# Graph network kernel: six pieces of the copy in flight, and GpSimd's gather and scatter program of the first stage written out with a lead of eleven sets

## The edit

- `IN_FLIGHT`: six pieces of the copy are in flight in place of three, on six semaphores.
- GpSimd's program of the phase is written out for all 98 sets, without a loop. Eleven sets (44 tiles) are gathered before the first scatter; the lead then falls evenly from 11 to 5 sets, so that between two scatters there are 4 gathers and at times 3.
- Twelve buffers of gathered rows in place of four. The other engines' work on a set comes eight beats later in their loops, whose bodies now hold twelve beats; the copy of a set's columns becomes a step of its own. The weights, and the tensors of the phase's end, lie in the same twelve buffers.
- The four small gathers and the transfers into `begin` move into `node_projections`: the gathers to the start of GpSimd's program there, the transfers to the end of SyncE's.

```diff
+IN_FLIGHT = 6
...
         to, frm = k["x1_chunks"][i]
-        if i >= 3:
-            eng.wait_ge(k["x1_copied"][i % 3], 16 * (i // 3))
-        eng.dma_start(to, frm).then_inc(k["x1_copied"][i % 3], 16)
+        c = i % IN_FLIGHT
+        if i >= IN_FLIGHT:
+            eng.wait_ge(k["x1_copied"][c], 16 * (i // IN_FLIGHT))
+        eng.dma_start(to, frm).then_inc(k["x1_copied"][c], 16)
...
-    T, U = k["t"], 4
+    T, U, X = k["t"], 4, 12
     assert T % M == 0
     SETS = T // M
+    L, AHEAD, KEPT = 8, 11, 5
...
-        gidx = [ph.sb(f"gidx{q}", [P, M], I32) for q in range(U)]
-        xd = [ph.sb(f"xd{q}", [P, M, D]) for q in range(U)]
+        gidx = [ph.sb(f"gidx{q}", [P, M], I32) for q in range(X)]
+        rows_in = ph.sb("xd", [P, X, M * D])
+        xd = [rows_in[:, q, :].rearrange("p (m d) -> p m d", m=M) for q in range(X)]
+        late = [rows_in[:, 3 + q // 2, q % 2 * 512:q % 2 * 512 + 512] for q in range(10)]
...
+        ones = ph.sb("ones", [P, P])
+        counts, some, last, empty, gap = [a[:, 0:NH] for a in late[0:5]]
+        placed = [a[:, 0:NH] for a in late[5:7]]
+        totals = [a.rearrange("p (c l) -> p c l", c=NC) for a in late[7:9]]
...
+        differ = rows_in[0:k["h1"], 2, :].rearrange("p (i t) -> p i t", i=2)
...
-        gathered, added = ph.sems("gathered", U), ph.sem("added")
-        w = Weights(ph, wl, wr, w_parts, k["a1"], k["h1"])
+        gathered, added = ph.sems("gathered", X), ph.sem("added")
+        w = Weights(ph, wl, wr, w_parts, k["a1"], k["h1"], rows_in[:, 8:10, :], rows_in[:, 10, :])
...
-            sp.wait_ge(at_first_in, 16 * NC)
-            for c in range(NC):
-                n = min(P, T - c * P)
-                sp.dma_start(k["begin"][0:1, c * P:c * P + n], at_first[0:n, c:c + 1]).then_inc(begin_in, 16)
...
-            pipeline(act, SETS, U, [(5, drain), (4, normalise), (3, deviation)])
+            pipeline(act, SETS, X, [(L + 5, drain), (L + 4, normalise), (L + 3, deviation)])
...
-            pipeline(pe, SETS, U, [(1, row_of), (5, total), (3, histogram)])
+            pipeline(pe, SETS, X, [(L + 1, row_of), (L + 5, total), (L + 3, histogram)])
...
                 ins.then_inc(s["hot_ready"], 1)
 
             def stage(t):
                 wait_count(dve, gathered[t.slot], 16 * M * t.u)
                 nc.vector.tensor_copy(gidx[t.slot][:], k["ci"][:, bass.ds(M * t.n, M), 1]).then_inc(s["gidx_ready"], 1)
+
+            def stage_columns(t):
                 wait_count(dve, s["sidx_ready"], t.n - U + 1)
                 wait_count(dve, s["row_ready"], t.n - U + 1)
-                nc.vector.tensor_copy(cols[t.slot][:], k["li"][:, bass.ds(M * t.n, M), :]
+                nc.vector.tensor_copy(cols[t.slot % U][:], k["li"][:, bass.ds(M * t.n, M), :]
...
-            pipeline(dve, SETS, U, [(4, inverse), (0, stage), (3, offset), (4, shift), (2, match), (3, index), (2, hot),
-                                    (3, statistics), (3, moments)])
+            pipeline(dve, SETS, X, [(L + 4, inverse), (0, stage), (L, stage_columns), (L + 3, offset), (L + 4, shift),
+                                    (L + 2, match), (L + 3, index), (L + 2, hot), (L + 3, statistics),
+                                    (L + 3, moments)])
 
             dve.wait_ge(s["counted"], SETS)
+            dve.wait_ge(s["normed"], SETS - 6)
...
         def _(pool):
-            def gather(t):
-                pool.wait_ge(s["gidx_ready"], t.n + 1)
-                wait_count(pool, s["normed"], t.n - U + 1)
-                settle(pool, k["passed"]["pool"])
+            def gather(tile):
+                n, i = divmod(tile, M)
+                c = n % X
+                if i == 0:
+                    pool.wait_ge(s["gidx_ready"], n + 1)
+                    wait_count(pool, s["normed"], n - X + 1)
+                pool.indirect_dma_start(xd[c][:, i, :], None, x, bass.IndirectOffsetOnAxis(gidx[c][:, i:i + 1], 0),
+                                        bounds_check=k["n"] - 1).then_inc(gathered[c], 16)
+
+            def scatter(n):
+                pool.wait_ge(s["sidx_ready"], n + 1)
+                pool.wait_ge(s["sums_ready"], n + 1)
+                wait_count(pool, added, 16 * M * n)
                 for i in range(M):
-                    pool.indirect_dma_start(xd[t.slot][:, i, :], None, x,
-                                            bass.IndirectOffsetOnAxis(gidx[t.slot][:, i:i + 1], 0),
-                                            bounds_check=k["n"] - 1).then_inc(gathered[t.slot], 16)
-
-            def scatter(t):
-                if t.static and t.n == 0:
+                    pool.indirect_dma_start(x1, bass.IndirectOffsetOnAxis(sidx[n % U][:, i:i + 1], 0),
+                                            sums[n % U][:, i, :], None, bounds_check=k["n"] + M * P - 1,
+                                            compute_op=ALU.add).then_inc(added, 16)
+
+            done = 0
+            for n in range(SETS):
+                ahead = AHEAD - (AHEAD - KEPT) * n / (SETS - KEPT)
+                upto = min(T, int(M * (n + ahead)))
+                while done < upto:
+                    gather(done)
+                    done += 1
+                if n == 0:
                     for i, copied in enumerate(k["x1_copied"]):
-                        pool.wait_ge(copied, 16 * ((k["x1_copies"] - i + 2) // 3))
-                pool.wait_ge(s["sidx_ready"], t.n + 1)
-                pool.wait_ge(s["sums_ready"], t.n + 1)
-                wait_count(pool, added, 16 * M * t.n)
-                settle(pool, k["passed"]["pool"])
-                for i in range(M):
-                    pool.indirect_dma_start(x1, bass.IndirectOffsetOnAxis(sidx[t.slot][:, i:i + 1], 0),
-                                            sums[t.slot][:, i, :], None, bounds_check=k["n"] + M * P - 1,
-                                            compute_op=ALU.add).then_inc(added, 16)
-
-            pipeline(pool, SETS, U, [(6, scatter), (1, gather)])
-            pool.wait_ge(values_out[1], 16 * NC)
-            for c in range(NC):
-                pool.indirect_dma_start(at_first[:, c:c + 1], None, rowv.rearrange("(v o) -> v o", o=1),
-                                        bass.IndirectOffsetOnAxis(k["first_dst_i"][:, c:c + 1], 0),
-                                        bounds_check=rowv.shape[0] - 1).then_inc(at_first_in, 16)
+                        pool.wait_ge(copied, 16 * ((k["x1_copies"] - i - 1) // IN_FLIGHT + 1))
+                scatter(n)
             pool.wait_ge(added, 16 * M * SETS)
-            pool.wait_ge(at_first_in, 16 * NC)
...
-        self.fold, self.junk = ph.sb("fold", [P, self.KC, 2 * H]), ph.sb("junk", [P, 2 * self.F])
+        self.w = ph.sb("weights", [P, self.KC, 2 * self.F]) if w is None else w
+        self.junk = ph.sb("junk", [P, 2 * self.F]) if junk is None else junk
+        self.fold = ph.sb("fold", [P, self.KC, 2 * H])
...
-def node_projections(nc, k, x1, w_parts, xl, xe):
+def node_projections(nc, k, x1, w_parts, xl, xe, rowv):
...
+        at_first, at_first_in, begin_in = ph.sb("at_first", [P, NC], I32), ph.sem("at_first_in"), ph.sem("begin_in")
...
+            sp.wait_ge(at_first_in, 16 * NC)
+            for c in range(NC):
+                n = min(P, k["t"] - c * P)
+                sp.dma_start(k["begin"][0:1, c * P:c * P + n], at_first[0:n, c:c + 1]).then_inc(begin_in, 16)
             for q in range(U):
                 sp.wait_ge(stored[q], 16 * ((R.supers - q) // U + 1))
+            sp.wait_ge(begin_in, 16 * NC)
...
+            for c in range(NC):
+                pool.indirect_dma_start(at_first[:, c:c + 1], None, rowv.rearrange("(v o) -> v o", o=1),
+                                        bass.IndirectOffsetOnAxis(k["first_dst_i"][:, c:c + 1], 0),
+                                        bounds_check=rowv.shape[0] - 1).then_inc(at_first_in, 16)
```

More of the change, by code:

```diff
@@ L660, in weighted_scatter @@
         at_hi = [ph.sb(f"at_hi{q}", [P, M, NH], BF16) for q in range(2)]
[L661 to L664, removed]
+        ones = ph.sb("ones", [P, P])
+        counts, some, last, empty, gap = [a[:, 0:NH] for a in late[0:5]]
+        placed = [a[:, 0:NH] for a in late[5:7]]
+        totals = [a.rearrange("p (c l) -> p c l", c=NC) for a in late[7:9]]
         place_t = [ph.sb(f"place_t{q}", [P, NC, P], I32) for q in range(2)]
-        last_f, at_first = ph.sb("last_f", [P, R.tiles]), ph.sb("at_first", [P, NC], I32)
+        last_f = ph.sb("last_f", [P, R.tiles])
         dfirst, dlast = ph.sb("dfirst", [P, 512]), ph.sb("dlast", [k["h1"], 514])
-        differ = ph.sb("differ", [k["h1"], 2, 512])
+        differ = rows_in[0:k["h1"], 2, :].rearrange("p (i t) -> p i t", i=2)
         count_ps, chain_ps = ph.ps("count", [P, 512]), ph.ps("chain", [P, 512])
         bank = [chain_ps, count_ps]
-        zeros, cleared, at_first_in = ph.sb("zeros", [P, pads[0].shape[1]]), ph.sem("cleared"), ph.sem("at_first_in")
+        zeros, cleared = ph.sb("zeros", [P, pads[0].shape[1]]), ph.sem("cleared")
```

(56 more changed lines are left out.)

## The program it belongs to

```python
h = jnp.maximum(_layernorm(x, axis=-1), 0.0)
x = x + _L0_gnn_ref(h, edge_weight, src, dst)
# _L0_gnn_ref(h, values, row, col):
#     msgs = values[:, None] * h[col]
#     out = jax.ops.segment_sum(msgs, row, num_segments=50000)
h = jnp.maximum(_layernorm(x, axis=-1), 0.0)
x = x + _L1_gnn_ref(h, edge_index, L1_gnn_W1l, L1_gnn_W1r, L1_gnn_a1, L1_gnn_b1, L1_gnn_W2l, L1_gnn_W2r, L1_gnn_a2, L1_gnn_b2)
```

## Where the time went without the edit

| what | us |
| --- | --- |
| median of 3 runs (lowest, highest) | 6363.96 (6355.83, 6369.61) |
| the profiled execution: its own time, its span | 6360.01, 6358.3 |
| GpSimd waits for the first gather's indices, up to | 125.68 |
| mean of one indirect DMA on GpSimd: scatter with add (x392), gather (x392) | 1.576, 1.057 |
| end of the issue of a set's last add (284.05) to the end of VectorE's wait for its landing (286.26) | 2.2 |
| DMA engines' busy share in 80 to 120, 120 to 160, 160 to 200, 200 to 240 us | 0.87, 0.91, 0.86, 0.81 |
| moved in the same stretches, GB/s | 236, 302, 277, 263 |
| the same in 280 to 1460 us, share and GB/s | 0.49, 81 |

### Its profile

The page is one execution under the profiler, slowest core; times in us unless marked ns, Lnnn a source line. Parts: engine busy times, 40 slices in busy tenths (PEclk is TensorE's granted clock), DMA queues, the critical chain, the costliest instruction groups (busy, mean ns, idle before and its releaser), DMA issues. The chain is left out here.

```text
span 6358.3 us, 125894 instructions
## 1 busy us (share of the span) xinstructions
PE 4633.6 (73%) x25998; PEld 3875.2 (61%) x25998; DVE 5009.2 (79%) x20948; ACT 3841.6 (60%) x10322; POOL 3874.0 (61%) x3946
## 2 busy tenths in 40 slices
PE   1356565666999999978888859999999978881000
PEld 1244444445999999944444449999999955551000
DVE  3366666665888888889999959998999989994666
ACT  0122222224777777779999958888888854442333
POOL 1488888884333333344444448888888877775776
PEclk9677777778999999999999979999999999995555
DMA  7644444445666666589999955655555569997998
GB/s 235 178 81 81 81 81 81 81 81 121 215 222 217 212 220 221 207 304 352 352 348 348 336 185 198 203 184 195 178 190 174 178 206 290 292 288 254 326 314 278
DMA packets 689202, 1365.06 MB, mean 215 GB/s; under 512 B 104740, under 2 KB 315133, under 8 KB 688872
## 3 DMA queue, kind: packets, MB, share of 16 engines
q1 hardware_dynamic: 450456, 809.03, 39.0%
q0 software_dynamic: 226656, 500.50, 27.9%
q10 hardware_dynamic: 11824, 52.96, 2.2%
HBM read 862.14 MB, written 623.75 MB: 234 GB/s over the span
## 5 line engine op out<-in xcount | busy, mean ns | idle before, releaser
L1356 POOL DMA_INDIRECT ed_gl<-xl,ed_idx x784 | 834.0, 1064 | 625.7 <-ACT ed_v L1383 414.6
L1953 PE MATMUL np_op<-w_part,np_hTa 128*128 128x258 f32 x6256 | 1041.2, 288 | 43.9 <-DVE np_lr L1858 43.7
L1532 PE MATMUL ed_spread<-ed_xe,ed_pick 128*128 128x258 f32 x2352 | 738.1, 424 | 264.8 <-DVE ed_pick L1411 188.2
L1953 PEld LDWEIGHTS np_op<-w_part,np_hTa 128*128 128x128 f32 x6256 | 861.7, 190 | 69.7 <-issue 69.2
L1027 POOL DMA_INDIRECT xr<-np_lr,np_at x391 | 383.4, 980 | 804.1 <-ACT np_lr L1201 782.3
L1532 PEld LDWEIGHTS ed_spread<-ed_xe,ed_pick 128*128 128x128 f32 x2352 | 400.9, 196 | 680.4 <-DVE ed_pick L1411 466.8
L1239 PE MATMUL np_lp<-w_part,np_hTa 128*128 128x344 f32 x3128 | 771.9, 329 | 0.0
L952 POOL DMA_INDIRECT x<-l_sums,l_sidx x392 | 617.7, 1576 | 218.3 <-issue 187.7
L1367 ACT ACTIVATE ed_ab<-ed_g 128x512 f32<-128x512 f32 (+1 forms) x784 | 410.4, 524 | 376.6 <-DVE ed_g L1419 362.5
L1429 DVE CUSTOM_DVE_ANT_0 ed_ab<-ed_ab,kept_a,ed_g 128x128 f32<-128x128 f32 (+1 forms) x1960 | 635.9, 362 | 0.0
L719 ACT ACTIVATE l_sd<-l_mv,kept_eps 128x4 f32<-128x4 f32 x98 | 29.2, 298 | 1002.7 <-DVE l_mv L871 1002.7
(11 more groups left out here) (286 smaller groups left out, 13006.7 us busy)
## 6 DMA issues: line engine op xcount, KB each, us to landing
oute<-ed_out SPq DMA_DIRECT2D x49, 2080.0 KB
ed_xe<-xr SPq DMA_DIRECT2D x392, 258.0 KB
xl<-np_lr SPq DMA_DIRECT2D x65, 1548.0 KB
np_l<-xl SPq DMA_DIRECT2D x65, 1536.0 KB
ed_xe<-xr SPq DMA_DIRECT2D x392, 129.0 KB
oute<-ed_out SPq DMA_DIRECT2D x49, 1032.0 KB
xl<-np_lr SPq DMA_DIRECT2D x65, 774.0 KB
x<-in_x_dram SPq DMA_DIRECT2D x125, 400.0 KB, 4.5
```

Source lines behind the costliest of these rows:

```text
L1356: pool.indirect_dma_start(gl[t.slot % U][:].rearrange("p b w -> p (b w)"), None, xl, bass.IndirectOffsetOnAxis(idx[S.q][:, S.j:S.j + 1], 0 ...
L1532: ins = nc.tensor.matmul(spread[t.slot % 2][:, b, 0:WB], pick[t.slot % 3][:], xe_rows[c % 3][:, t.slot % 4, b, :], start=True, stop=True)
L1953: ins = nc.tensor.matmul(op[q][:, i, 0:G + 2], h[:, c * P:(c + 1) * P], w_parts[part][:, c, i, :], start=(n == 0), stop=(n == 3 * KC - 1))
```

## Expected

The copy was taken to bound the phase up to 238 us, GpSimd's issuing from then on. Savings of 32 + 20 + 7 = 59 us gave 6305 us, with a range of 6287 to 6328 us.

## On the chip

Slower: a run takes 1.4% more time than it did.

The changed kernel took 6452.85 us (median of 4 runs, 6448.48 to 6455.03) beside 6361.1 us of the kernel before: a ratio of 1.0144, 95% interval 1.0129 to 1.0159. The profiled execution has a span of 6446.7 us, 88.4 us more than before.

What follows compares the result with a forecast made beforehand.

Steps and rivals of the forecast that it cites:

- 24 more gathers in GpSimd's idle time ahead of the first scatter, 32 us: Before the first scatter: 24 more gathers, 1.32 us each, go into GpSimd's idle 85.82 us, saving 32 us.
- Six pieces of the copy in flight fill the DMA engines, 20 us: Copy before the first scatter, 238 us: six in flight fill engines at eight to nine tenths, saving about 20 us.
- The small gathers and transfers are most of what stands at the end of the phase, 7 us: Last scatter to next phase's first load, 16 us: moving the small gathers and transfers gives 7 us back.
- Three gathers between two scatters cost nothing: Between scatters: three gathers take about 4 us, longer than the 2.2 us an add needs to land; no cost.
- The written-out program changes no gap, and nothing else is lost: GpSimd's written-out program: gaps between its DMAs stay at 0.30 us, as for gathers already ahead of the loop.
- The way to a slower kernel that I gave, instructions that come too late on GpSimd: GpSimd after first scatter: gaps grow from 0.30 to 0.45 us, adding 111 us, about 6415 us; chance of slower 0.04.

## Review

### Why the prediction was wrong

The prediction was 6305 us, from three savings in the rewritten phase, with nothing lost anywhere. The measured time is 6452.85 us, beside 6361.1 us before. The main cause: VectorE's loop in the phase behind, `node_projections`, itself unchanged, loads its code anew at every turn, since its place in VectorE's instruction stream has moved. VectorE stands 6.5 us at each jump back of this loop, and the trace has 87 instruction packets in 1080 us of the phase, against 8 before. The phase takes 1355.8 us in place of 1217.8 us. With 161 idle instructions put ahead of the loop, and all else as changed, it takes 1219.8 us, and the kernel is 0.8% faster than before; with 95 of them in the kernel before, without the change, the phase takes 1326.8 us and the kernel is 1.8% slower.

- *24 more gathers in GpSimd's idle time ahead of the first scatter, 32 us.* Right: from the first to the last scatter 31.5 us were saved.
- *Six pieces of the copy in flight fill the DMA engines, 20 us.* Right: the first scatter starts 19.9 us earlier, although the added gathers move data at the same time. The busy share between 160 and 200 us went from 0.86 to 0.99.
- *The small gathers and transfers are most of what stands at the end of the phase, 7 us.* Half of that: from the last scatter to the next phase's first load 3.4 us of 16.0 us were saved. With the gathers and transfers put back alone the stretch took 18.0 us, against 12.6 us in the changed kernel, so 12.6 us of the stretch stay without them.
- *Three gathers between two scatters cost nothing.* Right: GpSimd's waits for the landing of a scatter are 11.0 us in 3 places, and were 11.3 us in 3.
- *The written-out program changes no gap, and nothing else is lost.* This is the step that failed. GpSimd's gaps stayed at 0.30 us, but the sum put all phases behind at nothing without a reason, and `node_projections` lost 138.0 us. I looked for late instructions only on the engine whose program was written out. VectorE's loop in the rewritten phase grew with it, from 4 to 12 beats, and everything behind it on VectorE moved by 1119 places. The way to a slower kernel that I gave, instructions that come too late on GpSimd, names the right kind of cost on the wrong engine and in the wrong phase.

Of the three savings 54.8 us of 59 came, and two kernels without reloads in `node_projections` bear them out in the time: with 161 idle instructions ahead of its loop 52.3 us, and with 33 of them 57.2 us, under the kernel before on the same chip. Against them stand 138.0 us in `node_projections` and 5.1 us behind it, whose cause these runs do not show.

A turn costs more than TensorE's wait for VectorE. The loop jumps back some 18 times, so a turn costs about 138.0/18 = 7.7 us, and TensorE's wait is 5.6 us of it. The windows of the changed kernel around one of VectorE's gaps, which lies at 1590.5 to 1597.1 us, show the rest. A line gives the window, its us, the busy us of PE, PEld, DVE, ACT and POOL with their instructions, the granted TensorE clock, the DMA share and GB/s:

```profile
1580.00:1590.00 10.00, 10.00 (x69) 9.95 (x68) 8.63 (x47) 7.83 (x18) 3.38 (x4) 1.00 0.68 212
1590.00:1597.00 7.00, 2.41 (x16) 2.15 (x15) 0.47 (x4) 4.22 (x9) 2.17 (x3) 0.91 0.74 265
1597.00:1604.00 7.00, 6.01 (x26) 6.03 (x27) 5.44 (x30) 0.60 (x2) 0.00 (x0) 0.60 0.00 1
1604.00:1614.00 10.00, 10.00 (x67) 9.94 (x67) 7.82 (x39) 8.17 (x19) 2.94 (x3) 1.00 0.43 122
```

TensorE had been idle for 5.58 us, and in the 7 us after it the granted clock is 0.60, between the full level of 2.4 GHz and the lower one of 1.2 GHz: it ran 26 matmuls in 6.01 busy us, and 69 in the 10 us at full clock ahead of the gap. At that rate the 26 would have taken 3.8 us, so the lower clock costs about 2.2 us a turn by this estimate. TensorE bounds this phase (it is busy 100 us of each 100 in the kernel with 161 idle instructions), so both parts are lost for good.

The instruction packets grow in the rewritten phase as well: VectorE's loop there has grown from 204 to 588 instructions, and the queue that carries `node_projections`' packets brings 60 between 250 and 1400 us, 3 before. No loss shows there: the stretch of the scatters became 31.5 us shorter, as forecast, since GpSimd bounds that phase and VectorE is busy 742 of 1120 us.

### What to carry to other kernels

Writing out a loop moves all code behind it on that engine, so look at the loops of later phases on every engine whose program got longer, not only at the engine that was written out. A gap ahead of the first instruction of a loop body, once a turn, that goes with instruction packets, points to a code reload; the trace may put it down to "issue" or to another engine's work that is in time elsewhere. Where the engine that stalls feeds the bound one, a few dozen idle instructions in a hidden place ahead of the loop can take it away, if they put it in a good place: here 33 of them turned 1.4% slower into 0.9% faster, and with 60 it stayed slower, by 1.55%.

### What the runs showed of the hardware

A loop's place is here the number of instructions ahead of it in VectorE's program. It was moved by the change itself and by idle instructions, one-element memsets, put ahead of the loop.

- An unchanged loop of 352 instructions on VectorE ran with 8 instruction packets or with 87 to 91 in the same stretch of 1080 us, according to its place. With 8, `node_projections` took 1217.8 to 1219.8 us, with 87 to 91 it took 1314.0 to 1362.8 us.
- The Trainium skill (Runtime: NRT & Kernel Launch, Instruction fetch mechanics) says that a taken branch whose target is out of the pages that are kept forces a fetch before execution goes on. The traces agree: a gap of 6.6 us at the jump, with packets. The same section puts a page at 16 KiB, 256 instructions, and two of them on most engines. Here the packets hold 8.2 KB (0.71 MB in 87), half of that, and the good places are not one stretch in each 256 instructions: the loop of 352 is free of reloads at 18 and 146 modulo 256, with reloads at 45 and 90 on one side and at 185 and 241 on the other. One good stretch in each 128 fits all runs, and the measurement decides.
- Of 128 places the loop of 352 was tried at five: free at 18, not at 45, 57, 90 and 113. A loop of 286 in a later phase was free at 44, 67 and 100, not at 11 and 127. Loops that may touch three blocks of 128 but not four would fit both, if the blocks begin some 12 places behind the multiples of 128 in the program as built. That is argued from these places and not shown.
- The size of a gap does not follow from the place alone: at 241 modulo 256 it was 6.6 us in the changed kernel, and up to 5.1 us with up to 2.1 us behind it in the kernel before with 95 idle instructions. Why stays open.
